# A cross-attention stage with 16 heads of 64: scores and sums on four tiles of the array, keys and values of all batches ahead

### What is the reference?

```
xn = layernorm(x)
q = xn @ Wq       # 256 x 1024, heads of 64
k = ctx @ Wk      # 64 x 1024
v = ctx @ Wv      # 64 x 1024
a = softmax(q k^T * 64**-0.5)   # 16 heads, 256 x 64
x = x + concat(a v) @ Wo + bo
```

### What does the change do?

`wide_cross_attention` replaces `cross_attention` for the stage `ctx3`. It projects keys and values of all 16 batches in its lead-in and keeps them. In a batch the scores go as products of 64 rows by 64 columns on four tiles of the array, two heads over two column halves; the probabilities are the moving side of the weighing, which gives the heads already turned. The sums of all heads come from products with a matrix of ones, VectorE takes one reciprocal of 128x256 a batch, and products with a selector spread it over the heads' rows. `F` is one bank for queries, sums and output, `MX` one for transposes, estimates and shifts, `O` two banks for heads and spread reciprocals. The unused table `sel_head` is no longer built. The lines below are the core of the diff.

```diff
--- before.py
+++ after.py
...
+def wide_cross_attention(nc, g, name, cfg):
...
+    D = cfg.D
+    NO, NR = H * D // P, P // D
+    NV, U, NQ = NO // 2, NO // 4, NO // 2
+    NJ = 2 * NO + NO * B // 8
+    ROWS = [slice(D * i, D * (i + 1)) for i in range(NR)]
+    HALVES = [slice(TC * c, TC * (c + 1)) for c in range(2)]
+    e_of = lambda ahead: [(f"e{e}", ahead) for e in range(4)]
+    mx = ring([("x", 0)] + e_of(0)[:2] + [("x", 1)] + e_of(0)[2:] + [("shift", 0)],
+              e_of(1)[:2] + [("x", 2)] + e_of(1)[2:] + [("shift", 1)])
+    f = ring([(f"q{k}", m) for m in range(2) for k in range(NQ)], [("out", -1), ("sum", 0)] + [(f"q{k}", 2) for k in range(NQ)])
+    o = ring([], [(f"r{u}", -1) for u in range(U)] + [(f"w{u}", 0) for u in range(U)])
...
+        SC = ctx.enter_context(nc.psum_tensor(f"{name}_scores", [P, 4, 512], F32))
+        O = ctx.enter_context(nc.psum_tensor(f"{name}_heads", [P, 2, 512], F32))
+        MX = ctx.enter_context(nc.psum_tensor(f"{name}_estimate", [P, 512], F32))
+        F = ctx.enter_context(nc.psum_tensor(f"{name}_front", [P, 512], F32))
...
+        jobs = ([("k", gr, 0) for gr in range(NO)] + [("v", m, 0) for m in range(0, B, 4 // NV)][:4]
+                + [("k", gr, 1) for gr in range(NO)] + [("v", m, 0) for m in range(0, B, 4 // NV)][4:])
+        assert len(jobs) == NJ
+        def kept(k):
+            what, at, half = jobs[k]
+            if what == "k":
+                return kall[:, at, 8 * half:8 * half + 8, :].rearrange("p b k -> p (b k)")
+            return vall[:, at:at + 4 // NV, :, :].rearrange("p b v d -> p (b v d)")
...
+            def reciprocal(n):
+                dve.wait_ge(s.summed, n + 1)
+                dve.reciprocal(rec[:, :], total[:, :]).then_inc(s.recip_done, 1)
+            def normalise(n, u):
+                dve.wait_ge(s.o_full, o(f"r{u}", n) + 1)
+                dve.tensor_tensor(out=oT[:, u, :, :].rearrange("p k q -> p (k q)"),
+                                  in0=O[:, :, :].rearrange("p c x -> p (c x)"),
+                                  in1=osb[:, u, :, :].rearrange("p c x -> p (c x)"), op=ALU.mult).then_inc(s.o_free, 1)
+            def body(n, p):
+                nx, last = has(n, 1), has(n, -1)
+                steps = ln_steps(dve, s, g, cfg, n + 3, 1 - p) if has(n, 3) else []
+                parts = [steps[i * len(steps) // 4:(i + 1) * len(steps) // 4] for i in range(4)]
+                def part(i):
+                    for step in parts[i]:
+                        step()
+                if nx:
+                    piece(n + 1, 0)
+                part(0)
+                if last:
+                    normalise(n - 1, 0)
+                if nx:
+                    piece(n + 1, 1)
+                part(1)
+                if last and U == 2:
+                    normalise(n - 1, 1)
+                if nx:
+                    piece(n + 1, 2)
+                if last:
+                    final(n - 1, 1 - p)
+                part(2)
+                reciprocal(n)
+                if nx:
+                    piece(n + 1, 3)
+                part(3)
...
+            def low(m, p, k):
+                wait_apart(pool, s.f_free, f(f"q{k}", m) + 1)
+                pool.tensor_copy(qlow[p][:, 2 * k:2 * k + 2, :], qT[p][:, 2 * k:2 * k + 2, :]).then_inc(s.low_ready, 1)
...
+            def queries(m, p, k):
+                act.wait_ge(s.f_full, f(f"q{k}", m) + 1)
+                act.activation(qT[p][:, 2 * k:2 * k + 2, :].rearrange("p g q -> p (g q)"), F[:, :], ACT.Copy
+                               ).then_inc(s.f_free, 1)
...
+            def heads(n, u):
+                act.wait_ge(s.o_full, o(f"w{u}", n) + 1)
+                act.activation(osb[:, u, :, :].rearrange("p c x -> p (c x)"), O[:, :, :].rearrange("p c x -> p (c x)"),
+                               ACT.Copy).then_inc(s.o_free, 1)
+            def sums(n):
+                act.wait_ge(s.f_full, f("sum", n) + 1)
+                act.activation(total[:, :], F[:, 0:T], ACT.Copy).then_inc(s.f_free, 1)
+                act.wait_ge(s.f_free, f("sum", n) + 1)
+                act.nop().then_inc(s.summed, 1)
...
+            def body(n, p):
+                exponent(n, 0)
+                exponent(n, 1)
+                if has(n, 2):
+                    transposed(n + 2)
+                for u in range(U):
+                    heads(n, u)
+                sums(n)
+                if has(n, 2):
+                    for k in range(NQ):
+                        queries(n + 2, p, k)
+                if has(n, 1):
+                    shift(n + 1, 1 - p)
...
+            def project(k):
+                what, at, half = jobs[k]
+                if k >= 4:
+                    pe.wait_ge((s.kv_act, s.kv_dve)[k % 2], k // 2 - 1)
+                bank = SC[:, k % 4, :]
+                if what == "k":
+                    last = pe.matmul(bank, cfg.wk[:, at * P:(at + 1) * P],
+                                     cfg.ctxT[:, 8 * half:8 * half + 8, :].rearrange("c b k -> c (b k)"), start=True, stop=True)
+                else:
+                    w = NV * P
+                    for b in range(512 // w):
+                        for c in range(2):
+                            last = pe.matmul(bank[HALVES[c], b * w:(b + 1) * w], cfg.ctxT[:, at + b, :],
+                                             cfg.wv[:, :].rearrange("k (v c d) -> k v c d", c=2, d=P)[:, :, c, :],
+                                             start=True, stop=True, skip_group_check=True)
+                last.then_inc(s.kv_full, 1)
+            def transposed(m, p):
+                wait_normed(pe, s, cfg, m)
+                wait(pe, s.mx_free, mx("x", m))
+                for t in range(NT):
+                    last = pe.transpose(MX[:, t * P:(t + 1) * P], g.xn[p][:, t, :], g.ident[:, :])
+                last.then_inc(s.mx_full, 1)
+            def queries(m, k):
+                if k == 0:
+                    pe.wait_ge(s.mx_free, mx("x", m) + 1)
+                wait(pe, s.f_free, f(f"q{k}", m))
+                for i in range(2):
+                    last = pe.matmul(F[:, i * T:(i + 1) * T], cfg.wq[:, (2 * k + i) * P:(2 * k + i + 1) * P], xq[:, :],
+                                     start=True, stop=True)
+                last.then_inc(s.f_full, 1)
...
+            def scores(n, u, p):
+                if u == 0:
+                    wait_apart(pe, s.mx_free, mx("shift", n) + 1)
+                    wait_apart(pe, s.f_free, f(f"q{NQ - 1}", n) + 1)
+                    wait_apart(pe, s.keys_ready, (NR + 1) * n + 1)
+                if has(n, -1):
+                    wait_apart(pe, s.exp_done, 2 * n if U == 1 else 2 * n - 1 + u)
+                for j in range(2):
+                    for i in range(NR):
+                        for c in range(2):
+                            pe.matmul(SC[HALVES[c], NR * u + i, j * T:(j + 1) * T], lane_sel[ROWS[i], 4 * u + 2 * j + c, :],
+                                      shiftT[p][ROWS[i], :], start=(j == 0), stop=False, skip_group_check=True)
+                for j in range(2):
+                    for i in range(NR):
+                        for c in range(2):
+                            gr = 4 * u + 2 * j + c
+                            mm = pe.matmul(SC[HALVES[c], NR * u + i, j * T:(j + 1) * T], km[p][ROWS[i], gr, :],
+                                           qT[p][ROWS[i], gr, :], start=False, stop=(j == 1), skip_group_check=True)
+                        if j == 1 and i % 2:
+                            mm.then_inc(s.scores_ready, 1)
+            def weigh(n, u, p):
+                wait_apart(pe, s.exp_done, 2 * n + (2 if U == 1 else u + 1))
+                if u == 0:
+                    wait_apart(pe, s.values_ready, n + 1)
+                if has(n, -1) or u:
+                    wait_apart(pe, s.o_free, o(f"w{u}", n))
+                for j in range(2):
+                    for i in range(NR):
+                        for c in range(2):
+                            mm = pe.matmul(O[ROWS[i], c, j * T:(j + 1) * T], V[p][HALVES[c], 2 * u + j, ROWS[i]],
+                                           prob[HALVES[c], NR * u + i, j * T:(j + 1) * T], start=(j == 0), stop=(j == 1),
+                                           skip_group_check=True)
+                mm.then_inc(s.o_full, 1)
+            def sums(n):
+                wait(pe, s.f_free, f("sum", n))
+                for v in range(NV):
+                    u, j = divmod(v, 2)
+                    for i in range(NR):
+                        mm = pe.matmul(F[ROWS[i], 0:T], ones_at[:, v, :], prob[:, NR * u + i, j * T:(j + 1) * T],
+                                       start=(v == 0), stop=(v == NV - 1), skip_group_check=True)
+                mm.then_inc(s.f_full, 1)
+            def spread(n, u):
+                if u == 0:
+                    pe.wait_ge(s.recip_done, n + 1)
+                pe.wait_ge(s.o_free, o(f"r{u}", n))
+                for c in range(2):
+                    for j in range(2):
```

(103 more changed lines are left out.)

190 lines of the change are left out of this document (added).

### What does the profiler show before the change?

The page is one execution under the profiler, slowest core; times in us unless marked ns, Lnnn a source line. Parts: engine busy times, 40 slices in busy tenths (PEclk is TensorE's granted clock), DMA queues, the critical chain, the costliest instruction groups (busy, mean ns, idle before and its releaser), DMA issues. The chain is left out here.

```text
span 2905.7 us, 56887 instructions
## 1 busy us (share of the span) xinstructions
PE 2218.8 (76%) x19825; PEld 1505.8 (52%) x19832; DVE 1738.2 (60%) x4577; ACT 959.8 (33%) x1697; POOL 692.1 (24%) x1208
## 2 busy tenths in 40 slices
PE   3888877569986888887868888787712259999946
PEld 1444433356663555555747766674301147777732
DVE  3666657654453656553356664477789955555559
ACT  1333334322223555553423333303422223333221
POOL 3333323200002444443411112532122210000020
PEclk9999979779996999998979999997955579999969
DMA  3000000000000000000000000000000000000000
GB/s 111 1 0 0 1 1 0 1 1 0 0 26 1 1 0 0 0 1 1 0 11 0 0 0 1 29 0 1 1 0 0 0 1 1 0 0 0 1 2 27
DMA packets 12085, 16.15 MB, mean 6 GB/s; under 512 B 2640, under 2 KB 7952, under 8 KB 11856
## 3 DMA queue, kind: packets, MB, share of 16 engines
q1 hardware_dynamic: 11984, 14.81, 1.6%
HBM read 12.71 MB, written 2.10 MB: 5 GB/s over the span
## 5 line engine op out<-in xcount | busy, mean ns | idle before, releaser
L695 DVE TENSOR_REDUCE own_top<-own_estimate 128x2 bf16<-128x512 f32 x256 | 165.6, 692 | 179.9 <-PE own_estimate L937 177.6
L150 POOL TENSOR_SCALAR veps<-mv 128x2 f32<-128x2 f32 x160 | 35.6, 222 | 793.1 <-DVE mv L185 791.9
L312 DVE TENSOR_REDUCE own_top<-own_estimate 128x2 bf16<-128x512 f32 (+1 forms) x192 | 123.4, 684 | 90.8 <-PE own_estimate L507 89.6
L152 POOL TENSOR_TENSOR rstd<-veps,minus_half 128x2 f32<-128x2 f32 x192 | 143.7, 748 | 16.0
L852 ACT ACTIVATE own_prob<-own_scores 128x1024 f32<-128x1024 f32 x128 | 124.1, 1021 | 40.0 <-PE own_scores L960 40.0
L2563 PE MATMUL third_bank<-identh,third_kh 128*128 128x128 bf16 x128 | 16.5, 310 | 156.0 <-ACT third_kh L2529 156.0
L373 POOL TENSOR_SCALAR_AFFINE_SELECT own_prob<-own_prob 128x512 f32<-128x512 f32 (+1 forms) x96 | 75.5, 788 | 205.1 <-ACT own_prob L435 205.1
L435 ACT ACTIVATE own_prob<-own_scores 128x1024 f32<-128x1024 f32 x96 | 93.1, 1021 | 94.7 <-PE own_scores L531 94.7
L766 POOL TENSOR_SCALAR_AFFINE_SELECT own_kept<-own_prob 128x512 f32<-128x512 f32 x128 | 78.2, 634 | 182.5 <-ACT own_prob L852 182.5
L1145 DVE TENSOR_REDUCE ctx_top<-ctx_estimate 128x8 bf16<-128x512 f32 x128 | 82.4, 685 | 35.4 <-PE ctx_estimate L1351 35.0
L2337 PE MATMUL first_bank<-weights_first,first_prob 128*128 128x128 f32 (+1 forms) x576 | 100.6, 297 | 0.0
(11 more groups left out here) (443 smaller groups left out, 6043.4 us busy)
## 6 DMA issues: line engine op xcount, KB each, us to landing
out_x<-X SPq DMA_DIRECT2D x16, 128.0 KB, 1.8
row_tile<-in_rows SPq DMA_DIRECT2D x1, 1728.0 KB, 13.3
weights_first<-in_L_w SPq DMA_DIRECT2D x3, 512.0 KB, 5.1
weights_first<-in_L_w SPq DMA_DIRECT2D x2, 256.0 KB, 4.4
weights_second<-in_L_w SPq DMA_DIRECT2D x2, 256.0 KB, 2.9
A<-in_L_q SPq DMA_DIRECT2D x1, 512.0 KB, 3.6
A<-in_L_o SPq DMA_DIRECT2D x1, 512.0 KB, 6.1
XA<-in_L_w SPq DMA_DIRECT2D x1, 512.0 KB, 6.3
```

The lines of the kernel that those rows point to most:

```text
L152: pool.tensor_tensor(out=buf.rstd[k][:, :], in0=buf.veps[k][:, :], in1=buf.minus_half[:, :], op=ALU.pow).then_inc(rstd, 1)
L312: dve.tensor_reduce(dst, src, AX_X, ALU.max, negate=True).then_inc(m_free[i % 2], 1)
L695: dve.tensor_reduce(top[:, :, 2 * (i % 2) + b, i // 2], two_groups(MX[b]), AX_X, ALU.max, negate=True).then_inc(free, 1)
```

### What were the times without the change?

| what | value |
|---|---|
| median of 3 runs | 2905.75 us (2891.1 to 2910.72) |
| the profiled execution | 2907.41 us, span 2905.7 us |
| TensorE busy, whole span | 2218.8 us (76%) |
| VectorE busy, whole span | 1738.2 us (60%) |
| ScalarE busy, whole span | 959.8 us (33%) |
| mean granted TensorE clock | 0.88 |

### Did it help?

The kernel now needs 2.3% more time.

| | median | runs |
|---|---|---|
| before | 2908.23 us (2891.1 to 2914.05) | 4 |
| after | 2962.42 us (2956.9 to 2983.01) | 4 |

The ratio is 1.023, with an interval of 1.019 to 1.027.

The account below looks back on a forecast made before the run. TensorE was taken to bound the rewritten stage. Lead-in +29 us, bodies and ending 387 against 392, and 4 less at the start gave +20, with some overlap +14: 2920 us, between 2885 and 2950.

Parts of the forecast that it names:

- no change as the likeliest case: Whole kernel: time within 1% of the kernel before, chance 0.59.
- slower as the next: Whole kernel: slower by over 1% than the kernel before, chance 0.28.
- 32 products at 0.86 us each, a lead-in of 54 us: Lead-in: key and value products take 27.5 us; with two batches' serial queries it grows from 25 to about 54 us.
- The whole sum: Whole kernel: lead-in +29 us, bodies and ending 387 against 392, start 4 less; +20 us, with some overlap +14.
- an overlap that no row showed: Whole kernel: some overlap the forecaster could not see lowers the added time from +20 to +14 us.
- No gain in a batch: Each batch's body: 18.5 us of TensorE work, 6.1 of waits and 0.3 for the loop make a 24.9 us period.
- Bodies and ending 387 us: All bodies and the ending: 16 times 24.9 us, less 24 for missing parts, plus 13 for the ending, against 392.
- 4 us for the table that is no longer built: Start of the kernel: 4 us less because a table is no longer built.
- The way in which it would end faster: Bodies: copies hide behind other products, a batch costs 18.5 us alone, about 2830 us; faster by over 1%: 0.13.

### Why was the prediction wrong?

The prediction gave 2920 us, between 2885 and 2950, with no change as the likeliest case and slower as the next; measured were 2962.4 us against 2908.2, ratio 1.023.

**The main cause.** The rewritten stage costs 72 us more than the old one, and 60 of these are its lead-in, the work ahead of the first batch: 85.3 us instead of 25.0. It projects keys and values of all 16 batches there, 32 products of 512 columns, and two batches' queries, all at 0.50 of full clock. Some 24 of the 60 us are the work itself and some 36 the lower clock: behind sixteen unused full products the same lead-in work took 48.1 us instead of 84.4, and the kernel 2932.6. With the same number of products filled up to 128 rows the lead-in took 56.2 us and the kernel 2932.8. The bodies, one a batch, could not pay for this, because what TensorE no longer had to do in a batch was spent in waits for copies: with queries on two banks and the shift ahead of them the bodies took 331.5 us instead of 404.0 and the kernel 2891.5. With both taken away it took 2862.2, a ratio of 0.990 to the kernel before.

**The step that failed: 32 products at 0.86 us each, a lead-in of 54 us.** That the work in the lead-in costs time was right, and so was the count; the cost of a product was off by a factor of two. The products took 1.73 to 1.77 us each, together 55.8 us and not 27.5, and the lead-in 85.3. The 0.86 us came from products of 128 rows in the middle of the old stage, where the clock stood at 0.98. These have 64 rows and begin at the lower clock, and nothing ahead of the first scores raised it. At full clock the estimate would have been 5 us too high (85.3 less 36.3 is 49.0 against the forecast 54). The profile before had a warning, in two windows of the old lead-in (columns: start and end, length, busy us of PE, PEld, DVE, ACT and POOL with their instructions, granted clock, DMA share, GB/s):

```profile
2352.00:2361.00 9.00, 7.79 (x26) 6.40 (x27) 4.59 (x12) 1.44 (x2) 1.26 (x4) 0.50 0.00 1
2361.00:2371.00 10.00, 6.40 (x34) 3.57 (x34) 4.79 (x9) 3.79 (x8) 0.00 (x0) 0.98 0.01 2
```

The old lead-in began at 0.50 too and came to 0.98 with its 128-row queries, of which the first three groups ran without a gap. The forecast gave no term to the clock.

**The whole sum.** The forecast had +29 us for the lead-in, -5 for bodies and ending, -4 at the start, and took 6 more off for an overlap that no row showed. Measured were +60.3, +12.0 and -0.2; of the overlap nothing was seen.

**No gain in a batch: right.** A batch was forecast at 18.5 us of work and 6.1 of waits, a period of 24.9. The undisturbed period is 24.8 on the mean, with TensorE busy for 19.7, and the waits sum to 5.1 us: 0.6 for each of three queries (forecast 1.0), 0.6 behind the sums (0.7), 1.5 ahead of the scores (1.2), 1.2 for the multiplication (1.2). That work came out 1.2 us higher and the waits 1.0 lower is for the most part bookkeeping: the profile calls a group of queries busy for 1.13 us where it stands alone, and in the old stage groups without a gap follow every 0.86, so four of them account for 1.1 us. From one group to the next are 1.81 us, so 0.95 are lost, as forecast. A copy of 512 columns kept its 0.60 us, and the waits for copies ate the gain.

**Bodies and ending 387 us: too low by 17.** From 2546 us on, every second period is 26.2 to 26.4 us, five in all (mean clock 0.93 or 0.94 in each); the mean of thirteen is 25.4, so they come to 6.5 us more than 13 times 24.9. The other 10 us are at the edges, 73.7 us where the forecast had 63.7. The first body begins at the lower clock, which by its first 5 us (2416.5 to 2421.6) is some 2.5 us, an estimate; the rest was not split. The longer periods go with the waits: three other kernels with the same waits had them too (26.4 to 26.5 us every second time, 24.8 between, with 128 rows, with 20 products left out and with unused products first), and with the shift and the last estimate moved ahead of the queries, with or without the second bank, there were none (23.46 and 20.6 us). What in the waits brings them on was not isolated.

**4 us for the table that is no longer built: wrong.** GpSimd was done with its tables 3.8 us earlier (at 17.64 and not 21.45 us), but VectorE began the first stage at 23.22 us instead of 23.43, so 0.2 us came of it. GpSimd was not what this start waited for.

**The way in which it would end faster: possible, not what the kernel did.** The forecast named a batch of its 18.5 us alone, and 2830 us. With the waits mostly gone the period was 20.6 us, of which 19.2 busy; the edit it takes is a second bank and an order.

**What remains open.** The medians differ by 54 us, the stages by 72. The difference fits the first stage of the program, which runs the same code in 350.8 or 364.6 us as the clock is granted at 0.98 or 0.93, and the kernel before itself spreads from 2884.9 to 2914.1 us. What decides between the two there was not looked into, and the executions that were not profiled don't show which of them they had.

### What carries over to other kernels?

Cost products moved to a lead-in by the clock they will meet there, and read it from the rows of the neighbouring lead-in: here products on half of the rows, begun at the lower clock, took twice the time, and either full rows or a few full products ahead gave most of it back (30 us of 2962). When tiling shortens the products of a body, look next at how many accumulators the copies can run behind: one bank for four successive query groups, and an order that put the shift's copy behind all of theirs, cost 72 us in sixteen batches. Subtract nothing for work taken off an engine until the trace shows that the next stage waits for it.

### What did the runs show of the hardware?

- Products that fill 64 of the 128 rows didn't raise the granted clock from 0.50, even in 33.9 us without a gap, but it stayed at 1.00 through 17.6 us of them once full products had raised it. With all 128 rows filled it rose from 0.50 to 1.00 while the first eight of the same products ran (9.29 us instead of 14.02). That TensorE was busy was not enough by itself, by the 33.9 us.
- Groups of full queries that are broken by waits for copies (2.07 us busy of 2.76) didn't raise it either: all eight of the kernel after ran at 0.50. Begun at the upper level, those of the second batch lost it in one kernel (1.13, then 2.07 us a group) and kept it in another (1.13 us throughout).
- Dips of the clock to the lower level lengthened every second period by 1.5 us, from 2546 us on, in bodies with 5.1 us of short waits (periods of 24.8 us otherwise), and none in those with 3.6 us of them (periods of 23.46 us) or 1.6 us (20.63 us), each from the sum of the waits in 300 us.
- Two products of 256 columns and the wait for the 0.60 us copy of their bank repeat every 1.81 us (2583.49 to 2585.30), against 0.94 on average when two banks alternate (2588.34 to 2592.08 in four groups).
- Four tiles of 64 by 64 took 1.03 to 1.09 us for eight f32 products of 256 columns (2588.34), 0.13 us each; four full products of 256 columns beside them took 1.95 us (2589.57), 0.49 us each.
